# A split of the weights in 2048 columns, with low parts written over the loaded tile and weights stored as contiguous tiles

### Which function is being tuned?

```python
xn = _ln(x, ln1_scale, ln1_bias)
q = _proj_heads(xn, Wq, bq)        # patch conv 8x8: (128 patches x 2048) @ (2048 x 16384)
k = _proj_heads(xn, Wk, bk)
v = _proj_heads(xn, Wv, bv)
q_fft = jnp.fft.rfft2(_x_to_patch(q))
k_fft = jnp.fft.rfft2(_x_to_patch(k))
out = jnp.fft.irfft2(q_fft * k_fft, s=(P, P))
out = _patch_to_x(out)
out = _ln(out, ln2_scale, ln2_bias)   # over the 32 depth indices
o = v * out
o = o.transpose(0, 2, 3, 1, 4).reshape(B, H, W, HEADS * DIM)
y = _patch_conv(o, Wo, bo)         # (128 x 16384) @ (16384 x 2048)
```

### What does the change do?

`ring` has eight slots of 1 MB in place of four, and `w_lo` lies on the same memory, so that a low part overwrites the columns it was made from; a slot is loaded again when TensorE is done with it. `w_hi` has four slots of 2048 columns. ScalarE and VectorE split 2048 columns in one instruction, and the operations that stood behind a half `u` now stand behind a unit `g` of two halves. TensorE's order is as before, with one wait per unit. The four weights are laid out on the host so that each 1 MB piece is contiguous, 8 KB per partition; before, the pieces of Wq, Wk and Wv were read as 2 KB runs.

```diff
-SLOTS, PIECE = 4, 4
-SPLITS, SUB = 8, 2
+PIECE, UNITS = 4, 4
+UNIT = PIECE * 512
+SLOTS, HI_SLOTS = 8, 4
+SUB = 2
...
-        split_size = SPLITS * SUB * 512
-        arena = sb("arena", [128, 2 * split_size])
-        w_hi, w_lo = (nc.alloc_sbuf_tensor_at(n, [128, SPLITS, SUB * 512], f32r, offset=arena_at + i * 4 * split_size)
-                      for i, n in enumerate(("w_hi", "w_lo")))
+        ring_size = SLOTS * UNIT
+        arena = sb("arena", [128, ring_size + HI_SLOTS * UNIT])
+        ring = arena[:, 0:ring_size].rearrange("p (s n) -> p s n", s=SLOTS)
+        w_lo = nc.alloc_sbuf_tensor_at("w_lo", [128, SLOTS, UNIT], f32r, offset=arena_at)
+        w_hi = nc.alloc_sbuf_tensor_at("w_hi", [128, HI_SLOTS, UNIT], f32r, offset=arena_at + 4 * ring_size)
         q_swap_at = -(-nc.sbuf_base // 32) * 32
...
-        ring = sb("ring", [128, SLOTS, PIECE * 512])
...
+        units_before = lambda tile: 2 * UNITS * tile[0] + UNITS * tile[1]
...
-            rows = lambda w: w.rearrange("a b c f -> (a b c) f").rearrange(
-                "(g k p) (d m) -> d g p k m", p=128, k=PIECE, m=M)
-            wq, wk, wv = rows(Wq), rows(Wk), rows(Wv)
-
-            wo = Wo.rearrange("a b c f -> (a b c) f").rearrange(
-                "(p j h d) n -> d j p h n", p=PIX, j=CH, h=HP)
-
             def load(tile, g, src):
 
-                need(sp, lo_done, subs_before(tile) + 2 * g - 2 * SLOTS + 2)
-                sp.dma_start(ring[:, g, :], src).then_inc(arrived[g], 16)
-
-            def in_rows(tile, w, d):
+                need(sp, mm_done, subs_before(tile) + 2 * g - 2 * SLOTS + 2)
+                slot = UNITS * tile[1] + g
+                sp.dma_start(ring[:, slot, :], src).then_inc(arrived[slot], 16)
+
+            def tile_rows(tile, w, d):
                 for g in range(4):
                     load(tile, g, w[d, g])
...
-            def split(tile, u):
+            def high(tile, g):
                 r, odd = tile
-                m = subs_before(tile) + u
-                slot = u // 2
-                if u % 2 == 0:
-                    act.wait_ge(arrived[slot], 16 * (2 * r + odd + 1))
-                need(act, mm_done, m - SPLITS + 1)
-                s_.activation(w_hi[:, u % SPLITS, :], ring[:, slot, bass.ts(u % 2, SUB * 512)],
-                              ACT.Copy).then_inc(hi_done, 1)
+                slot = UNITS * odd + g
+                act.wait_ge(arrived[slot], 16 * (r + 1))
+                need(act, mm_done, subs_before(tile) + 2 * g - 2 * HI_SLOTS + 2)
+                s_.activation(w_hi[:, g, :], ring[:, slot, :], ACT.Copy).then_inc(hi_done, 1)
...
-                for u in range(SUBS):
-                    if before or u >= 4:
-                        split((d, 0), u)
+                for g in range(UNITS):
+                    if before or g >= 2:
+                        high((d, 0), g)
                     if before == 1:
-                        resid_group(u)
-                    if u == 3 and before > 2:
+                        resid_group(2 * g)
+                        resid_group(2 * g + 1)
+                    if g == 1 and before > 2:
                         squares(d - 2)
-                    if u in (5, 6) and before:
-                        q_spectrum(d - 1, u - 5)
-                    if u == 7 and before:
+                    if g == 2 and before:
+                        q_spectrum(d - 1, 0)
+                        q_spectrum(d - 1, 1)
+                    if g == 3 and before:
                         row_k(d - 1)
-                for u in range(SUBS):
-                    split((d, 1), u)
+                for g in range(UNITS):
+                    high((d, 1), g)
                     if before == 1:
-                        resid_group(SUBS + u)
-                    if u == 0 and before:
+                        resid_group(SUBS + 2 * g)
+                        resid_group(SUBS + 2 * g + 1)
+                    if g == 0 and before:
                         q_spectrum(d - 1, 2)
-                    if u == 7:
+                    if g == 3:
                         row_q(d)
...
             def o_part(d, acc=Q_ACC):
 
-                for u in range(SUBS):
-                    split(o_tile(d - 1), u)
-                    if u == 3:
+                for g in range(UNITS):
+                    high(o_tile(d - 1), g)
+                    if g == 1:
                         v_out(d, subs_before(o_tile(d - 1)), acc)
-                    if u == 5:
+                    if g == 2:
                         scale_ln(d)
 
             o_part(1, K_ACC)
             def v_part(d):
-                for u in range(SUBS):
-                    split(v_tile(d), u)
-                    if u == 3:
+                for g in range(UNITS):
+                    high(v_tile(d), g)
+                    if g == 1:
                         o_high(d - 1, subs_before(v_tile(d)))
...
-            def split(tile, u):
-                r, odd = tile
-                m = subs_before(tile) + u
-                dve.wait_ge(hi_done, m + 1)
-                v.tensor_tensor(w_lo[:, u % SPLITS, :], ring[:, u // 2, bass.ts(u % 2, SUB * 512)],
-                                w_hi[:, u % SPLITS, :].bitcast(f32), ALU.subtract).then_inc(lo_done, 1)
+            def low(tile, g):
+                slot = UNITS * tile[1] + g
+                dve.wait_ge(hi_done, units_before(tile) + g + 1)
+                v.tensor_tensor(w_lo[:, slot, :], ring[:, slot, :], w_hi[:, g, :].bitcast(f32), ALU.subtract
+                                ).then_inc(lo_done, 1)
...
             def qk(d, before):
 
-                for u in range(SUBS):
-                    split((d, 0), u)
-                    if u < 4 and not before:
-                        x_low(u)
-                    if u in (0, 4) and before == 2:
-                        add_bo(u // 4)
-                    if u == 1 and before > 1:
+                for g in range(UNITS):
+                    low((d, 0), g)
+                    if not before:
+                        x_low(g)
+                    if before == 2:
+                        add_bo(g)
+                    if g == 0 and before > 1:
                         centre(d - 2, first=before == 2)
-                    if u == 2 and before:
+                    if g == 1 and before:
                         q_col(d - 1)
-                    if u == 3 and before > 2:
+                    if g == 1 and before > 2:
                         add_y(d - 2)
-                    if u == 5 and before > 2:
+                    if g == 2 and before > 2:
                         add_sq(d - 2)
-                for u in range(SUBS):
-                    split((d, 1), u)
-                    if u in (1, 4) and before == 2:
-                        add_bo(2 + u // 4)
-                    if u == 2 and before:
+                for g in range(UNITS):
+                    low((d, 1), g)
+                    if g == 1 and before:
                         k_col(d - 1)
-                    if u == 5 and before:
+                    if g == 2 and before:
                         product_re(d - 1)
-                    if u == 6 and before:
                         product_im(d - 1)
...
             def o_part(d):
-                for u in range(SUBS):
-                    split(o_tile(d - 1), u)
-                    if u == 2:
+                for g in range(UNITS):
+                    low(o_tile(d - 1), g)
+                    if g == 1:
                         norm(d)
-                    if u == 6:
+                    if g == 2:
                         times_v(d)
 
             o_part(1)
             with dve.Fori(2, DIM) as d:
-                for u in range(SUBS):
-                    split(v_tile(d), u)
-                    if u == 4:
+                for g in range(UNITS):
+                    low(v_tile(d), g)
+                    if g == 1:
                         o_low(d - 1)
                 o_part(d)
...
             def blocks(tile, u, places):
 
-                m = subs_before(tile) + u
-                pe.wait_ge(lo_done, m + 1)
+                g = u // 2
+                if u % 2 == 0:
+                    pe.wait_ge(lo_done, units_before(tile) + g + 1)
                 for k in range(SUB):
-                    hi, lo = (w[:, u % SPLITS, bass.ts(k, 512)] for w in (w_hi, w_lo))
+                    cols = bass.ts(SUB * (u % 2) + k, 512)
+                    hi, lo = w_hi[:, g, cols], w_lo[:, UNITS * tile[1] + g, cols]
                     acc, a_hi, a_lo, start, stop = places(SUB * u + k)
...
+    for n in ("L0_conv_Wq", "L0_conv_Wk", "L0_conv_Wv"):
+        w = arrays[n].reshape(4, PIECE, 128, DIM, M)
+        arrays[n] = np.ascontiguousarray(w.transpose(3, 0, 2, 1, 4)).reshape(DIM, 4, 128, PIECE * M)
+    w = arrays["L0_conv_Wo"].reshape(PIX, CH, HP, DIM, FEAT)
+    arrays["L0_conv_Wo"] = np.ascontiguousarray(w.transpose(3, 1, 0, 2, 4)).reshape(DIM, CH, 128, FEAT)
```

(96 more changed lines are left out.)

### Where does the old version spend its time?

The page is one execution under the profiler, slowest core; times in us unless marked ns, Lnnn a source line. Parts: engine busy times, 40 slices in busy tenths (PEclk is TensorE's granted clock), DMA queues, the critical chain, the costliest instruction groups (busy, mean ns, idle before and its releaser), DMA issues.

```text
span 1766.7 us, 23926 instructions
## 1 busy us (share of the span) xinstructions
PE 1676.5 (95%) x7286; PEld 1309.2 (74%) x7286; DVE 1521.1 (86%) x1580; ACT 1241.7 (70%) x1384; POOL 18.8 (1%) x26
## 2 busy tenths in 40 slices
PE   2999999999999999999989999999999998999988
PEld 2777777777777777777757777777777776777676
DVE  7888888888888888888798999998999987998673
ACT  4877777777777777777657777777777767777521
POOL 0000000000000000000000000000000000000021
PEclk9999999999999999999999999999999998999889
DMA  5999999999999999999859999999999999999600
GB/s 187 347 320 322 322 315 317 326 316 315 322 322 317 316 326 313 320 323 313 300 200 344 349 359 352 354 360 350 353 348 364 346 321 355 348 347 348 244 1 24
DMA packets 222724, 544.51 MB, mean 308 GB/s; under 512 B 8370, under 2 KB 8499, under 8 KB 206004
## 3 DMA queue, kind: packets, MB, share of 16 engines
q1 hardware_dynamic: 222420, 543.02, 89.0%
q10 hardware_dynamic: 288, 1.28, 0.2%
HBM read 543.22 MB, written 1.05 MB: 308 GB/s over the span
## 4 chain that ended last, share of the span: by engine, by line
PE 57%; DMA 19%; DVE 12%; issue 7%; ACT 5%; DVEq 0%; POOL 0%; SPq 0%; ACTq 0%; POOLq 0%
PE bank L908 15%; PE bank L910 15%; PE bank L909 15%; DMA ring<-in_L_conv_Wo 11%; DVE w_lo L652 8%; DMA ring<-in_L_conv_Wv 6%; ACT w_hi L367 4%; PE bank L938 2%; PE bank L927 2%; PE bank L933 2%; PE bank L943 2%; PE bank L944 2%; PE bank L1075 1%; DVE prod_re L763 1%; DVE prod_im L659 1%
## 5 line engine op out<-in xcount | busy, mean ns | idle before, releaser
L652 DVE TENSOR_TENSOR w_lo<-ring,w_hi 128x1024 fp32r<-128x1024 f32 x1024 | 1213.4, 1220 | 170.1 <-ACT w_hi L367 166.9
L367 ACT ACTIVATE w_hi<-ring 128x1024 fp32r<-128x1024 f32 x1024 | 1050.6, 1054 | 383.1 <-PE bank L910 202.7
L908 PE MATMUL bank<-w_hi,x_hi 128*128 128x512 f32 x1536 | 648.6, 422 | 19.8 <-DVE w_lo L652 19.6
L910 PE MATMUL bank<-w_hi,x_lo 128*128 128x512 f32 x1536 | 602.5, 392 | 0.0
L909 PE MATMUL bank<-w_lo,x_hi 128*128 128x512 f32 x1536 | 601.7, 392 | 0.0
L908 PEld LDWEIGHTS bank<-w_hi,x_hi 128*128 128x128 f32 x1536 | 290.1, 189 | 107.5 <-DVE w_lo L652 42.1
L909 PEld LDWEIGHTS bank<-w_lo,x_hi 128*128 128x128 f32 x1536 | 290.4, 189 | 78.8 <-issue 23.0
L910 PEld LDWEIGHTS bank<-w_hi,x_lo 128*128 128x128 f32 x1536 | 289.6, 189 | 62.8
L908 PE MATMUL bank<-w_hi,o_hi 128*128 128x512 f32 x512 | 213.6, 417 | 20.2 <-DVE w_lo L652 19.4
L909 PE MATMUL bank<-w_lo,o_hi 128*128 128x512 f32 x512 | 202.3, 395 | 0.0
L910 PE MATMUL bank<-w_hi,o_lo 128*128 128x512 f32 x512 | 201.9, 394 | 0.0
(11 more groups left out here) (139 smaller groups left out, 754.7 us busy)
## 6 DMA issues: line engine op xcount, KB each, us to landing
ring<-in_L_conv_Wq SPq DMA_DIRECT2D x128, 1024.0 KB, 5.8
ring<-in_L_conv_Wk SPq DMA_DIRECT2D x128, 1024.0 KB, 5.6
ring<-in_L_conv_Wv SPq DMA_DIRECT2D x128, 1024.0 KB, 7.2
ring<-in_L_conv_Wo SPq DMA_DIRECT2D x128, 1024.0 KB, 7.4
store<-in_L_conv_kernel SPq DMA_DIRECT2D x1, 2048.0 KB, 18.5
store<-in_end_const SPq DMA_DIRECT2D x1, 1556.0 KB
store<-in_x SPq DMA_DIRECT2D x2, 512.0 KB, 7.2
store<-in_L_conv_bo ACTq DMA_DIRECT2D x1, 1024.0 KB, 9.2
```

The source lines that it names most:

```text
L367: s_.activation(w_hi[:, u % SPLITS, :], ring[:, slot, bass.ts(u % 2, SUB * 512)], ACT.Copy).then_inc(hi_done, 1)
L652: v.tensor_tensor(w_lo[:, u % SPLITS, :], ring[:, u // 2, bass.ts(u % 2, SUB * 512)], w_hi[:, u % SPLITS, :].bitcast(f32), ALU.subtract).t ...
L908: t_.matmul(acc, a_hi, hi, start=start, stop=False)
L910: last = t_.matmul(acc, a_lo, hi, start=False, stop=stop)
```

### What were the times without the change?

| | before |
|---|---|
| median of three runs | 1767.79 us |
| profiled execution, its time / its span | 1768.51 / 1766.7 us |
| TensorE matmul busy | 1676.5 us (95%) |
| VectorE busy | 1521.1 us (86%) |
| ScalarE busy | 1241.7 us (70%) |
| one copy to `w_hi`, 128x1024 | 1054 ns, 1024 times |
| one subtraction to `w_lo`, 128x1024 | 1220 ns, 1024 times |
| DMA over the span | 544.51 MB, 308 GB/s |

### Faster or slower?

New time over old: 1.1533, so slower.

The changed kernel takes 2039.2 us (median of four runs, 2036.98 to 2044.0) against 1768.1 us of the kernel before: a ratio of 1.1533, with a 95% interval of 1.1507 to 1.1559. It loses 271 us, where 155 us were forecast.

A forecast was written before the change was run, and what follows sets the result against it. TensorE was taken to bound Q/K, and a better weight layout to pay only in V/O, where gain and loss of some 74 us cancel. Adding 155 us of Q/K idle time to 1768 gave 1923 us, range 1880 to 1955.

The forecast's parts named there:

- The Q/K stage is bound by TensorE and cannot gain: Q/K stage: TensorE is busy for all 760 us looked at, 26.3 us per index, so it can only stay or lose.
- Each spectrum waits for its columns, 2.5 us, 62 times, 155 us: Q/K stage: col_buf ends 2.5 us behind the spectrum matmul's old start; TensorE idles twice per index, 155 us in all.
- Idle time costs only its own length: Whole kernel, never stated: the sum adds 155 us of idle time and has no term for TensorE's clock.
- In V/O, `times_v` ahead of a whole unit costs 2.4 us per index: V/O stage: times_v ahead of an O tile's last unit leaves 2.4 us idle per index, some 74 us over 31.
- The contiguous tiles give V/O some 74 us, which cancels this: V/O stage: contiguous tiles remove waits for Wv and low parts, at most some 74 us, cancelled by the times_v loss.

### Why the forecast had the direction right and the time wrong

The main cause of the 271 us is that operations now stand in VectorE's fixed order behind or ahead of whole units of 2048 columns that have nothing to do with them. The column operations (`q_col` and `k_col`, which write what a spectrum's matmul reads) come behind one low part (the subtraction that writes `w_lo`) too many, and `times_v` (the product of V with the normalised result) comes ahead of a low part that TensorE needs sooner. So TensorE waits in every depth index, and its clock falls behind some of these waits. With the two column operations put one unit earlier and `times_v` one unit later the kernel took 1711.6 us in place of 2039.2, below the 1768.1 of the kernel before. The forecast failed in two steps, the third and the fifth below. Step by step:

1. **The Q/K stage is bound by TensorE and cannot gain.** Right. With the columns earlier and `times_v` later, TensorE was busy throughout and an index took 26.3 us, as before the change.

2. **Each spectrum waits for its columns, 2.5 us, 62 times, 155 us.** Right in mechanism and size. The trace after shows 62 waits; the starts of matmuls on both sides of one lie 507.66 - 505.07 = 2.59 us apart, where 0.23 is normal, so it costs 2.4 us. With eight matmuls whose results nobody reads put into each wait, the clock stayed at 1.00 and an index took 31.2 us, 4.9 above the 26.3 of before, and 4.9 x 31 = 152 us. With the columns one unit earlier, and nothing else, the waits were gone and the kernel took 1827.0 us. The path from a freed slot to the columns is a copy of 1.91 us, a subtraction of 2.29 and the columns of 0.68, where 2.0, 2.33 and 0.68 were forecast.

3. **Idle time costs only its own length.** This was never said, but the sum rests on it: it has no term for the clock, and here the forecast failed. After some of the waits the granted clock stood at about half: 8 matmuls in 4 us at a mean of 0.57, then 47 in 10 us at 1.00. With eight unused matmuls in each wait the clock was 1.00 in the windows of both stages and the kernel took 1950.6 us (one run), so the lower clock cost 89 us. The Trainium skill, "TensorE: Matmul & The Clock Gate", section "HAM oscillation — how this bites in real kernels", describes a kernel that waits in every K tile and pays for the throttled clock each time. The trace agrees in part: the waits there are put at some 3 to 5 us, while here waits of some 2.4 us were enough, and the lower clock followed some of them, not each. The section "Terms" of the same page of the Trainium skill, "TensorE: Matmul & The Clock Gate", puts the penalty at the throttled time times the share of clock pulses withheld; an estimate by that page of the Trainium skill, at half of the pulses and a mean of 0.94 over 900 us, is 0.06 x 900 = 54 us. The runs show 1.8 us x 27.3 indices = 49 us for these 900 us.

4. **In V/O, `times_v` ahead of a whole unit costs 2.4 us per index.** Right. TensorE's matmuls wait 2.6 us per index for that low part (80.6 us at the O tiles), and the wait was gone with `times_v` one unit later. The timeline of the changed kernel has the cause:

```profile
1315.32 5.51 ACT L358 ACTIVATE w_hi<-arena 128x2048 fp32r<-128x2048 f32 x3
...
1319.65 0.69 DVE L646 TENSOR_TENSOR prod_im<-bank,small 128x512 f32<-128x512 f32 x1 [2.60 <-PE bank L957]
1320.38 0.69 DVE L756 TENSOR_TENSOR col_buf<-prod_im,q_spec 128x512 f32<-128x512 f32 x1
...
1323.33 0.50 PE L890 MATMUL bank<-w_hi,o_hi 128*128 128x512 f32 x1 [2.44 <-DVE w_lo L639]
```

The first of ScalarE's three copies is done at about 1317.2 us (a third of 5.51 us after 1315.32), and its low part could start then. But VectorE has `times_v` first, whose two passes write `prod_im` and `col_buf`: it stands idle for 2.60 us until TensorE has turned the rows of V, and starts the low part only at 1320.99. TensorE waits for it until 1323.33. The Trainium skill, "TensorE: Matmul & The Clock Gate", section "Architectural detail: the array is 16× 32×32, not 1× 128×128", calls the queues of ScalarE and VectorE strict FIFO, and this trace agrees: nothing passes the waiting instruction.

5. **The contiguous tiles give V/O some 74 us, which cancels this.** Wrong twice, in size and in cause. The 74.4 us that TensorE's weight loads waited for low parts before the change were taken as the gain, but they came from a window of 750 us that holds the entry to the stage and single waits of up to 9.6 us. From 1000 to 1400 us an index of the kernel before took 23.7 us, and the best measured is 22.2, so the steady loop could give 1.5 x 31 = 46 us. And not by the layout: alone it brought 9 us (1760.1 us), while the kernel with the columns earlier and `times_v` later took 1718.8 us with the old layout and 1711.6 with the new. Most of the gain is therefore in the rest of the change, and which part of that brings how much stays open. So the V/O stage could not pay for its waits: per index 2.8 us of wait (25.0 - 22.2, at the full clock) and 0.8 of clock stand against a gain of 1.5, a loss of 2.1 us where none was forecast.

The sum with the steps as measured: 152 us of waits and 1.8 x 31 = 56 us of clock in Q/K, 2.1 x 31 = 65 us in V/O, together 273 us against the 271 measured. That it comes so close is in part luck, as the V/O term is taken from one steady window: from the first `times_v` to the last the V/O stage took 793.0 us after the change and 737.3 before, 56 us more, and with the columns alone put earlier the kernel was 59 us above the one before.

### What carries over to other kernels?

When a pipeline gets a coarser unit, go through each operation that stands between the units in an engine's fixed order: behind how much foreign work does it now stand, which freed slot does that work wait for, and when does the consumer want the result? Two operations one unit earlier and one a unit later turned a loss of 271 us into a gain of 57. Where TensorE is made to wait a few microseconds in every round, look at the granted clock as well as at the wait; and read a gain from the time of one steady round, not from waits summed over a long window.

### What did the runs show of the hardware that was not expected?

- Idle stretches of some 2.4 us, two in 33 us, were enough to bring the granted clock to half behind some of them; 89 us of the 271 went that way. A stretch of 2 us without a matmul was followed by 4 us at a mean of 0.57. In the V/O stage, with one such stretch in an index, each index behind the first, from one `times_v` to the next, took either 25.0 or 26.6 us, and with the stretches filled 25.0 us.
- The DMA share told little of what was left. In the V/O stage before, it was 0.98 at 354 GB/s, which looked like a limit; the changed kernel with the columns earlier, `times_v` later and the same runs of 2 KB moved 377 GB/s at 1.01. At equal traffic (319 GB/s in its Q/K stage) runs of 2 KB showed a share of 0.95 and contiguous tiles 0.86, and an index took 26.3 us with both. The Trainium skill, "DMA: Bandwidth & Descriptors", section "Specifications", puts the smallest transfer for line rate at 512 B. The runs agree: 2 KB and 8 KB, both above that, moved 377 GB/s alike.
- One instruction on 2048 columns took VectorE 2288 ns, where two on 1024 took 2 x 1220 = 2440, and ScalarE 1909 ns, where two took 2 x 1054 = 2108.
